# A fused graph layer and expert layer: Pool's row transfers regrouped from fours to threes, and one group's sums moved

## The chip, the core and the metric

The kernel runs on one core of a Trainium2 chip. Its engines are TensorE (PE, matrix products), VectorE (DVE), ScalarE (ACT), GpSimd (Pool) and SyncE (SP, which here issues plain and transposing transfers); 16 DMA engines move the data. The metric is the device time of one execution in microseconds (us), as the median of several runs.

## What is computed

8192 tokens of 128 features in float32 pass a graph layer and a mixture-of-experts layer, both with residuals:

```python
x = x + gnn(layernorm(x), adj, ...)      # 128 graphs of 64 nodes
x = x + ffn(layernorm(x), ...)           # 8 experts, the best 2 of each token

def gnn(x, adj, W_rel, b_rel, W_root, gamma, beta):
    h = layer_norm(x, gamma, beta)
    agg = einsum('bij,bjh->bih', adj, h)
    return x + relu(agg @ W_rel + b_rel + h @ W_root)

def ffn(x, Wg, bg, W1, b1, W2, b2):
    scores = x @ Wg.T + bg
    top, idx = top_k(scores, 2)
    p = softmax(top)                      # two weights for each token
    for e in range(8):
        y = relu(x @ W1[e].T + b1[e]) @ W2[e].T + b2[e]
        out += combine[..., e] * y        # p where e is among the two, else 0
```

## The kernel before

**Tiles and groups.** The 8192 tokens are 64 tiles of 128 (`TILES`), four tiles make a quad (16 quads), and the tiles are split into five groups of 8, 16, 16, 16 and 8 tiles (`GS`). A group goes through these stages: the graph layer and the second norm of its quads, the routing (`route_first` to `route_blocks`: each token's two experts, and for each of its two places the row in a list sorted by expert), the scatter, the expert blocks, the gather, and the weighted sum.

**Scatter (line 354).** Pool sends every tile twice, once for each of the token's two experts, with an indirect transfer of 128 rows into `rows`, in HBM. Group g has 2 x `GS[g]` such transfers.

**Blocks.** The sorted list is worked off in 84 blocks over the five groups (12, 20, 20, 20 and 12, `NB`; first blocks at `P0` = 0, 12, 32, 52, 72). SP loads two blocks (a chunk) with a transposing transfer into `XT`, four chunks deep (line 251). For block p TensorE makes the first layer (`hidden`, lines 1041 to 1043, 12 matmuls), ScalarE its ReLU in high parts (`high_half`, line 849), VectorE the low parts (`low_half`, line 614); TensorE makes the second layer of the block before (`output`, lines 1061 to 1063, 18 matmuls into the one bank `PY`), and ScalarE copies it to `YB` (`y_copy`, line 857), which raises `y_made` by one. The next `output` waits for that copy. SP stores each chunk of `YB` to `yrows` (line 261).

**Gather (line 370) and sum.** When all rows of a group are stored, Pool fetches for every tile its two rows of results with two indirect transfers into `YG`, which holds four quads. VectorE's `combine(n)` (lines 629 and 635) adds quad n's two results with their weights to `X`, and SP stores the quad (`store_out`, line 255).

**What sets the order.** Every engine's stream is written out by hand, in the loops `for p in range(NP)`. Pool's order is scatter 0, scatter 1, gather 0, scatter 2, scatter 3, gather 1, scatter 4, gather 2, gather 3, gather 4. From scatter 1 to gather 3, `pace` holds Pool before every four transfers (two tiles) until `y_made` has a given value; `PACE_S` and `PACE_G` have the first value of a group, and the fours go on by `four * 6 // 5`: over 0, 1, 2, 3, 4, 6, 7, 8 blocks for a group of 16 tiles. Scatter 0 and gather 4 aren't paced. `COMBINE` says after which block's `low_half` VectorE makes a quad's sum, and SP stores it when its own loop is five blocks further. Quads that don't stand there (10 to 15) are summed after the last block. `gather` waits before quad n for the sum of quad n - 4, whose place in `YG` it takes.

**The neighbours.** `START`, `FINISH`, `STATS` and `ROUTE` place the graph layer of later groups, their statistics and their routing among the blocks: the last graph work stands near block 40, the last routing (group 4) at blocks 40 to 45.

Of the kernel before, what the change touches and what calls it, by code (L numbers as in the profile page):

```python
# [64 lines left out]
STATS = {2: 0, 3: 8, 4: 28}  # L65
ROUTE = {2: 15, 3: 26, 4: 40}

PACE_S = {1: 1, 2: 18, 3: 29, 4: 49}
PACE_G = {0: 12, 1: 39, 2: 53, 3: 72}
COMBINE = {0: 29, 1: 31, 2: 50, 3: 53, 4: 56, 5: 59, 6: 67, 7: 69, 8: 72, 9: 74}  # L70


def turns(n, j, ring):

    return len(range(j, n, ring))
# [6 lines left out]
def build(nc, x, adj, wgn, w1, w2, b1, b2, kf, kh, out):  # L82
    ctx = ExitStack()
    with ctx:
# [6 lines left out]
        def sem(name):  # L91
            return ctx.enter_context(nc.semaphore(name))
# [98 lines left out]
        y_done, y_made = sem("y_done"), sem("y_made")  # L191
# [41 lines left out]
        def _(sp):  # L233
            def load_adj(n):
                d = quad(ADJ, n).rearrange("p (t c) -> p t c", c=P)
                s = adj[:, n * GT * 64:(n + 1) * GT * 64].rearrange("p (t c) -> p t c", c=64)
                sp.dma_start(d[0:64, :, 0:64], s[0:64]).then_inc(adj_in[n % 4], 16)
                sp.dma_start(d[64:P, :, 64:P], s[64:P]).then_inc(adj_in[n % 4], 16)
# [14 lines left out]
            def store_out(n):  # L253
                sp.wait_ge(combined, n + 1)
                sp.dma_start(out[:, n * GW:(n + 1) * GW], X[:, n * GW:(n + 1) * GW]).then_inc(out_done, 16)
# [54 lines left out]
            for p in range(NP + 1):  # L310
# [6 lines left out]
                for n in START:  # L317
                    if n >= 10 and p == START[n - 4] + 2:
                        sp.wait_ge(conv_done, n - 3)
                        load_adj(n)  # L320
                for n, at in COMBINE.items():
                    if p == at + 5:
                        store_out(n)
            for n in range(NQ):
                if n not in COMBINE or COMBINE[n] + 5 > NP:
                    store_out(n)
            sp.wait_ge(out_done, NQ * 16)

        @block.gpsimd
        def _(pool):  # L330
            nc.gpsimd.memset(ADJ[:, :], 0.0).then_inc(adj_zero, 1)
            nc.gpsimd.memset(ZERO, 0.0).then_inc(zero_made, 1)
            nc.gpsimd.memset(B2[:, :], 0.0).then_inc(b2_zero, 1)

            def pace(first, four):

                pool.wait_ge(y_made, first + four * 6 // 5)

            def scatter(g):
                pool.wait_ge(slots_made, g + 1)  # L340
                pool.wait_ge(xlo_made, Q0[g + 1])
                pool.wait_ge(xhi_made, Q0[g + 1])
                pool.wait_ge(zero_out[g % 2], 16)
                if g >= 2:

                    for j in range(XR):
                        pool.wait_ge(xb_in[j], 16 * turns(C0[g - 1], j, XR))
                for t in range(GS[g]):
                    if g in PACE_S and t % 2 == 0:
                        pace(PACE_S[g], t // 2)  # L350
                    for k in range(2):
                        col = 2 * T0[g] + k * GS[g] + t
                        src = (g % 2 * TM + t) * 2 * P
                        nc.gpsimd.indirect_dma_start(  # L354
                            rows[g % 2], bass.IndirectOffsetOnAxis(ap=IDX[:, col:col + 1], axis=0),
                            XHL[:, src:src + 2 * P].bitcast(F32), None).then_inc(scattered[g], 16)

            def gather(g):
                for j in range(YR):
                    pool.wait_ge(y_out[j], 16 * turns(C0[g + 1], j, YR))  # L360
                for t in range(GS[g]):
                    n = Q0[g] + t // GT
                    if n >= GR and t % GT == 0:
                        pool.wait_ge(combined, n - GR + 1)
                    if g in PACE_G and t % 2 == 0:
                        pace(PACE_G[g], t // 2)
                    for k in range(2):
                        col = 2 * T0[g] + k * GS[g] + t
                        dst = ((n % GR * GT + t % GT) * 2 + k) * 2 * P
                        nc.gpsimd.indirect_dma_start(  # L370
                            YG[:, dst:dst + 2 * P], None, yrows[g],
                            bass.IndirectOffsetOnAxis(ap=IDX[:, col:col + 1], axis=0)).then_inc(gathered[n], 16)

            scatter(0)
            scatter(1)
            gather(0)
            scatter(2)
            scatter(3)
            gather(1)
            scatter(4)  # L380
            gather(2)
            gather(3)
            gather(4)
            for n in range(NQ):
                pool.wait_ge(gathered[n], 2 * GT * 16)

        @block.vector
        def _(dve):
# [199 lines left out]
            def route_blocks(g):  # L588
                m, b = GS[g], NX[g]
                bef = BEF[:, 0:b * E].rearrange("p (b e) -> p b e", e=E)  # L590
                bep, bel = BEP[:, 0:b], BEL[:, 0:b]

                def ends(at, sums):
                    once(nc.vector.tensor_tensor(bef, KF[0:1, at:at + b].unsqueeze(2).to_broadcast([1, b, E]),
                                                 sums[0:1, :].unsqueeze(1).to_broadcast([1, b, E]), ALU.is_ge))
                ends(K_AT[m] + b, LEND)
                once(nc.vector.tensor_reduce(bel, bef[:, :, 0:E - 1], AXX, ALU.add))
                ends(K_AT[m], PEND)
                once(nc.vector.tensor_reduce(bep, bef[:, :, 0:E - 1], AXX, ALU.add))

                once(nc.vector.tensor_tensor(bel, bel, bep, ALU.subtract))
                once(nc.vector.tensor_tensor(bel, bel, bef[:, :, E - 1], ALU.mult))
                once(nc.vector.tensor_tensor(bep, bep, bel, ALU.add))
                nc.vector.tensor_scalar(BEI[:, X0[g]:X0[g + 1]], bep, float(P), None, ALU.mult).then_inc(experts_made, 1)
                p1 = PR[:, 2 * T0[g]:2 * T0[g] + m]
                dve.wait_ge(ex_made, g + 1)
                once(nc.vector.tensor_scalar(DEN[:, 0:m], EX[:, 0:m], 1.0, None, ALU.add))
                once(nc.vector.reciprocal(p1, DEN[:, 0:m]))
                once(nc.vector.tensor_tensor(PR[:, 2 * T0[g] + m:2 * T0[g] + 2 * m], EX[:, 0:m], p1, ALU.mult))
# [15 lines left out]
            def combine(n):  # L625
                g = group_of(n, Q0)
                dve.wait_ge(gathered[n], 2 * GT * 16)
                parts = YG[:, n % GR * 4 * GW:(n % GR + 1) * 4 * GW].rearrange("p (k b d) -> p k b d", b=2, d=P)
                once(nc.vector.tensor_tensor(parts[:, :, 0, :], parts[:, :, 0, :], parts[:, :, 1, :], ALU.add))  # L629
                for e in range(2):  # L630
                    for k in range(GT):
                        t = n * GT + k
                        y = parts[:, 2 * k + e, 0, :]
                        pr = 2 * T0[g] + e * GS[g] + t - T0[g]
                        ins = nc.vector.scalar_tensor_tensor(tile(X, t), y, PR[:, pr:pr + 1], tile(X, t), ALU.mult, ALU.add)  # L635
                        if e == 0:
                            step(ins)
                    if e == 0:
                        settle()
                ins.then_inc(combined, 1)  # L640
# [72 lines left out]
            for p in range(NP):  # L713
# [30 lines left out]
                for g, at in ROUTE.items():  # L744
# [8 lines left out]
                    if p == at + 5:  # L753
                        route_blocks(g)
                for n, at in COMBINE.items():
                    if p == at:
                        combine(n)
            for n in range(NQ):
                if n not in COMBINE:
                    combine(n)  # L760
# [443 lines left out]
```

## Time and profile before

| | |
|---|---|
| median of 3 runs | 604.7 us (601.39 to 605.14) |
| profiled execution, its own time | 607.14 us |
| its span, first to last instruction | 605.4 us |
| mean granted TensorE clock | 0.817 |
| busy: PE, DVE, ACT, POOL | 67%, 53%, 42%, 42% |
| indirect transfers by Pool | 128 in scatters, 128 in gathers |

Times in the rows are counted in microseconds from the start of the span. Busy time is what an instruction occupied its engine; a matmul's end is modelled, its start isn't. A granted clock of 1.0 is TensorE's full 2.4 GHz, 0.5 is 1.2 GHz. A wait is put down to the instruction whose signal ended it; "remote" is a signal whose sender the profile doesn't see, and "issue" time in which the engine waited for nothing that the profile shows.

### The profile page before, as it was taken

What the parts mean: (1) busy time and instruction counts of PE and PEld (TensorE: products, weight loads), DVE (VectorE), ACT (ScalarE), POOL (GpSimd) and SP (SyncE); (2) the same over time, 40 slices, a digit from 0 to 9 for tenths busy, and PEclk for the clock granted to TensorE, in tenths of its full rate; (3) what the DMA queues carried; (4) which work ended last, traced back from release to release, by engine and by line L of the source; (5) the groups of instructions that cost most, each with busy time, mean ns of one, the idle gap of its engine ahead of it and who ended that gap; (6) DMA issues with size and microseconds to landing.
All of it is one profiled execution on the core that took longest, in us unless ns stands there. A gap on an engine that the chain in (4) does not pass through costs nothing.

```text
span 605.4 us, 10614 instructions
## 1 busy us (share of the span) xinstructions
PE 407.4 (67%) x3339; PEld 336.0 (56%) x3339; DVE 318.9 (53%) x1039; ACT 253.6 (42%) x519; POOL 252.8 (42%) x263
## 2 busy tenths in 40 slices
PE   3897484786868768785694957766667798376500
PEld 3883364576767657663573846654556677255400
DVE  5779398336725844387453355244433277212752
ACT  3778251375857654542363513321323454122200
POOL 2006304555063165525555365467546002545271
PEclk9879568698979979886898687788778799678855
DMA  8941732221834333263253464633567445445442
GB/s 293 350 178 53 245 70 79 75 79 37 203 110 133 84 96 79 77 139 83 69 119 109 122 154 114 184 109 109 149 174 159 124 123 141 143 122 157 122 150 67
DMA packets 88582, 78.45 MB, mean 130 GB/s; under 512 B 57426, under 2 KB 78546, under 8 KB 87892
## 3 DMA queue, kind: packets, MB, share of 16 engines
q1 hardware_dynamic: 78292, 52.60, 30.8%
q0 software_dynamic: 10240, 25.18, 14.4%
q8 instruction: 32, 0.52, 0.4%
q14 instruction: 18, 0.15, 0.1%
HBM read 28.00 MB, written 39.06 MB: 111 GB/s over the span
## 4 chain that ended last, share of the span: by engine, by line
PE 38%; another core or an unknown queue 17%; issue 14%; DVE 13%; ACT 13%; POOL 2%; DMA 2%; ACTq 0%; DVEq 0%; SPq 0%; POOLq 0%
PE PY L1061 10%; PE PH L1041 5%; PE PY L1062 5%; PE PH L1043 5%; PE PH L1042 4%; ACT N L792 3%; ACT HH L849 3%; POOL YG L370 2%; PE PB L958 2%; ACT X L785 2%; PE PY L1063 2%; ACT YB L857 2%; DVE HL L614 2%; ACT N L774 1%
## 5 line engine op out<-in xcount | busy, mean ns | idle before, releaser
L354 POOL DMA_INDIRECT rows<-XHL,IDX x128 | 125.4, 980 | 183.5 <-DVE IDX L586 103.7
L614 DVE SCALAR_TENSOR_TENSOR HL<-PH,HH 128x512 f16<-128x512 f32 (+1 forms) x168 | 108.1, 671 | 171.8 <-ACT HH L849 119.0
L1061 PE MATMUL PY<-W,HH 128*128 x652 | 145.3, 306 | 70.3 <-ACT YB L857 43.4
L370 POOL DMA_INDIRECT YG<-yrows,IDX x128 | 123.1, 962 | 157.0 <-ACT YB L857 97.0
L849 ACT ACTIVATE HH<-PH 128x512 f16<-128x512 f32 (+1 forms) x168 | 93.7, 584 | 114.7 <-remote 58.9
L1062 PE MATMUL PY<-W,HL 128*128 x652 | 136.8, 240 | 0.4 <-issue 0.4
L1061 PEld LDWEIGHTS PY<-W,HH 128*128 128x128 f16 x652 | 71.1, 109 | 93.3 <-issue 80.0
L1041 PE MATMUL PH<-XT,W1H 128*128 128x256 f16 (+1 forms) x396 | 110.8, 283 | 11.8 <-issue 10.8
L1042 PE MATMUL PH<-XT,W1H 128*128 128x256 f16 (+1 forms) x396 | 110.3, 282 | 9.3 <-issue 9.3
L1043 PE MATMUL PH<-XT,W1L 128*128 128x256 f16 (+1 forms) x396 | 110.0, 282 | 7.8 <-issue 7.8
L857 ACT ACTIVATE YB<-PY 128x512 f32<-128x512 f32 x84 | 49.1, 585 | 144.2 <-remote 69.7
L1062 PEld LDWEIGHTS PY<-W,HL 128*128 128x128 f16 x652 | 71.0, 109 | 1.2 <-issue 0.2
L1041 PEld LDWEIGHTS PH<-XT,W1H 128*128 x396 | 43.2, 109 | 25.0 <-issue 16.1
L1043 PEld LDWEIGHTS PH<-XT,W1L 128*128 x396 | 42.8, 108 | 19.6 <-issue 13.3
L1042 PEld LDWEIGHTS PH<-XT,W1H 128*128 x396 | 42.9, 108 | 14.7 <-issue 10.0
L1063 PE MATMUL PY<-B,KH 128*128 x163 | 39.2, 241 | 2.2 <-issue 2.2
L635 DVE SCALAR_TENSOR_TENSOR X<-YG,PR,X 128x128 f32<-128x128 f32 x128 | 36.5, 348 | 1.1
L501 DVE SCALAR_TENSOR_TENSOR XHL<-N,XHL 128x512 f16<-128x512 f32 x16 | 10.8, 689 | 33.7 <-ACT XHL L811 30.8
L785 ACT ACTIVATE X<-X,SHI,SC 128x128 f32<-128x128 f32 x64 | 26.2, 482 | 0.0
L774 ACT ACTIVATE N<-X,SHI,SCI 128x127 f32<-128x127 f32 x52 | 21.3, 484 | 10.7 <-issue 8.9
L629 DVE TENSOR_TENSOR YG<-YG 128x1024 f32<-128x1024 f32 x16 | 19.5, 1217 | 11.8 <-DMA YG<-yrows,IDX 11.8
L966 PE MATMUL PA<-WF,T 128*128 128x128 f32 x96 | 20.7, 300 | 3.7 <-ACT U L804 3.7
(191 smaller groups left out, 498.9 us busy)
## 6 DMA issues: line engine op xcount, KB each, us to landing
yrows<-YB SPq DMA_DIRECT2D x37, 512.0 KB
rows<-XT SPq DMA_DIRECT2D x2, 2496.0 KB, 12.6
YG<-in_w SPq DMA_DIRECT2D x2, 2048.0 KB, 11.9
out<-X SPq DMA_DIRECT2D x16, 256.0 KB
X<-in_x SPq DMA_DIRECT2D x3, 1024.0 KB, 5.7
ADJ<-in_adj SPq DMA_DIRECT2D x32, 64.0 KB
rows<-XHL,IDX POOLq DMA_INDIRECT x128
YG<-yrows,IDX POOLq DMA_INDIRECT x128, 3.0
```

What stands on the lines that cost most here:

```text
L354: nc.gpsimd.indirect_dma_start(rows[g % 2], bass.IndirectOffsetOnAxis(ap=IDX[:, col:col + 1], axis=0), XHL[:, src:src + 2 * P].bitcast(F32 ...
L370: nc.gpsimd.indirect_dma_start(YG[:, dst:dst + 2 * P], None, yrows[g], bass.IndirectOffsetOnAxis(ap=IDX[:, col:col + 1], axis=0)).then_inc ...
L614: nc.vector.scalar_tensor_tensor(layer(HL[:, at:at + 2 * BW], p), layer(PH[p % 2 * 2 + h][:, :], p), 0.0, layer(HH[:, at:at + 2 * BW], p), ...
L785: ins = nc.scalar.activation(tile(X, t), tile(X, t), ACT.Identity, bias=SHI[:, at:at + 1], scale=SC1[:, t:t + 1])
L849: nc.scalar.activation(layer(HH[:, at:at + 2 * BW], p), layer(PH[p % 2 * 2 + h][:, :], p), ACT.Relu).then_inc((hia_made, hib_made)[h], 1)
L857: nc.scalar.mul(YB[:, at:at + 2 * width(p)], PY[:, 0:2 * width(p)], 1.0 / YS).then_inc(y_made, 1)
L1041: nc.tensor.matmul(o, wh, hi, start=True, stop=False)
L1042: nc.tensor.matmul(o, wh, lo, start=False, stop=False)
L1043: last = nc.tensor.matmul(o, wl, hi, start=False, stop=True)
L1061: nc.tensor.matmul(o, HH[:, at:at + P], both, start=c == 0, stop=False, skip_group_check=True)
L1062: nc.tensor.matmul(o[:, 0:P], HL[:, at:at + P], wh, start=False, stop=False, skip_group_check=True)
L1063: last = nc.tensor.matmul(o[:, 0:P], KH[:, H_B2M:H_B2M + P], B2[:, bass.ds(e, P)], start=False, stop=True, skip_group_check=True)
```

## The change

`pace` takes a step size in transfers, and the number of blocks (`blocks`) over which a number of steps (`runs`) is spread. Groups 1 and 2 in the scatter and group 0 in the gather keep fours, six blocks for five. From group 3's scatter on (scatter 3, gather 1, scatter 4, gather 2, gather 3) it is three transfers and one block for each step, and the first blocks of gather 1, scatter 4 and gather 2 are 40, 51 and 57 instead of 39, 49 and 53. The sums of group 2's quads 6 to 9 stand at blocks 71, 74, 76 and 78 instead of 67, 69, 72 and 74.

```diff
-PACE_S = {1: 1, 2: 18, 3: 29, 4: 49}
-PACE_G = {0: 12, 1: 39, 2: 53, 3: 72}
-COMBINE = {0: 29, 1: 31, 2: 50, 3: 53, 4: 56, 5: 59, 6: 67, 7: 69, 8: 72, 9: 74}
+PACE_S = {1: (1, 4, 5, 6), 2: (18, 4, 5, 6), 3: (29, 3, 1, 1), 4: (51, 3, 1, 1)}
+PACE_G = {0: (12, 4, 5, 6), 1: (40, 3, 1, 1), 2: (57, 3, 1, 1), 3: (72, 3, 1, 1)}
+COMBINE = {0: 29, 1: 31, 2: 50, 3: 53, 4: 56, 5: 59, 6: 71, 7: 74, 8: 76, 9: 78}
@@
-            def pace(first, four):
-                pool.wait_ge(y_made, first + four * 6 // 5)
+            def pace(first, size, runs, blocks, n):
+                if n % size == 0:
+                    pool.wait_ge(y_made, first + n // size * blocks // runs)
@@ scatter
-                    if g in PACE_S and t % 2 == 0:
-                        pace(PACE_S[g], t // 2)
                     for k in range(2):
+                        if g in PACE_S:
+                            pace(*PACE_S[g], 2 * t + k)
@@ gather
-                    if g in PACE_G and t % 2 == 0:
-                        pace(PACE_G[g], t // 2)
                     for k in range(2):
+                        if g in PACE_G:
+                            pace(*PACE_G[g], 2 * t + k)
```

## Rows read from the trace of the kernel before

**Rows 1.** The page, busy time of each engine with its share of the span

```profile
PE 407.4 (67%) x3339; PEld 336.0 (56%) x3339; DVE 318.9 (53%) x1039; ACT 253.6 (42%) x519; POOL 252.8 (42%) x263
```

**Rows 2.** The page's groups: line engine op, tiles xcount | busy, mean ns | idle before

```profile
L354 POOL DMA_INDIRECT rows<-XHL,IDX x128 | 125.4, 980 | 183.5 <-DVE IDX L586 103.7
...
L370 POOL DMA_INDIRECT YG<-yrows,IDX x128 | 123.1, 962 | 157.0 <-ACT YB L857 97.0
...
L635 DVE SCALAR_TENSOR_TENSOR X<-YG,PR,X 128x128 f32<-128x128 f32 x128 | 36.5, 348 | 1.1
...
L629 DVE TENSOR_TENSOR YG<-YG 128x1024 f32<-128x1024 f32 x16 | 19.5, 1217 | 11.8 <-DMA YG<-yrows,IDX 11.8
```

**Rows 3.** Waits, 271.1 to 472.8: us in total, times, longest us

```profile
ACT YB L857 <- remote: 47.5, 13, 6.6
POOL YG L370 <- ACT YB L857: 37.6, 11, 9.8
```

**Rows 4.** Windows: us; busy (xcount) of PE, PEld, DVE, ACT, POOL; clock, DMA share, GB/s

```profile
271.10:472.70 201.60, 137.22 (x1114) 109.38 (x1111) 90.05 (x249) 67.53 (x133) 109.48 (x112) 0.80 0.48 127
472.70:506.00 33.30, 31.04 (x317) 25.67 (x318) 18.93 (x38) 17.27 (x31) 0.00 (x0) 0.91 0.46 126
506.00:568.90 62.90, 42.12 (x375) 32.58 (x373) 23.80 (x47) 18.65 (x34) 30.25 (x32) 0.81 0.47 140
568.90:605.40 36.50, 0.00 (x0) 0.00 (x0) 18.19 (x49) 0.38 (x1) 16.55 (x16) 0.53 0.36 112
```

**Rows 5.** Timeline, ScalarE's copies 28, 61, 65, 66, 71, 83: start, us [idle before]

```profile
271.13 0.60 ACT L857 ACTIVATE YB<-PY 128x512 f32<-128x512 f32 x1 [1.97 <-PE PY L1063]
...
472.68 0.60 ACT L857 ACTIVATE YB<-PY 128x512 f32<-128x512 f32 x1 [6.58 <-remote]
...
485.99 0.60 ACT L857 ACTIVATE YB<-PY 128x512 f32<-128x512 f32 x1 [0.83 <-PE PY L1063]
488.74 0.60 ACT L857 ACTIVATE YB<-PY 128x512 f32<-128x512 f32 x1 [0.83 <-PE PY L1063]
...
505.98 0.38 ACT L857 ACTIVATE YB<-PY 128x256 f32<-128x256 f32 x1
...
568.93 0.38 ACT L857 ACTIVATE YB<-PY 128x256 f32<-128x256 f32 x1 [1.15 <-PE PY L1063]
```

**Rows 6.** Timeline, Pool: first, last of a four, next; first, last of eight, next

```profile
312.50 0.96 POOL L354 DMA_INDIRECT rows<-XHL,IDX  x1 [3.78 <-ACT YB L857]
...
316.29 0.96 POOL L354 DMA_INDIRECT rows<-XHL,IDX  x1 [0.30 <-issue]
319.29 0.96 POOL L354 DMA_INDIRECT rows<-XHL,IDX  x1 [2.05 <-ACT YB L857]
...
425.24 0.94 POOL L370 DMA_INDIRECT YG<-yrows,IDX  x1 [2.81 <-ACT YB L857]
...
433.98 0.95 POOL L370 DMA_INDIRECT YG<-yrows,IDX  x1 [0.30 <-issue]
437.77 1.07 POOL L370 DMA_INDIRECT YG<-yrows,IDX  x1 [2.85 <-ACT YB L857]
```

**Rows 7.** Timeline, ScalarE's copies about these two runs of transfers

```profile
311.63 0.60 ACT L857 ACTIVATE YB<-PY 128x512 f32<-128x512 f32 x1 [0.28 <-PE PY L1063]
...
318.42 0.60 ACT L857 ACTIVATE YB<-PY 128x512 f32<-128x512 f32 x1 [2.48 <-remote]
...
428.17 0.60 ACT L857 ACTIVATE YB<-PY 128x512 f32<-128x512 f32 x1 [2.23 <-PE PY L1063]
...
436.91 0.60 ACT L857 ACTIVATE YB<-PY 128x512 f32<-128x512 f32 x1 [3.09 <-remote]
```

**Rows 8.** Timeline, TensorE's matmuls: one `output`'s last; first and last of six

```profile
466.43 0.22 PE L1063 MATMUL PY<-B,KH 128*128 x1
...
518.38 0.27 PE L1041 MATMUL PH<-XT,W1H 128*128 128x256 f16 x1 [1.14 <-issue]
...
524.79 0.37 PE L1043 MATMUL PH<-XT,W1L 128*128 128x256 f16 x1 [1.05 <-issue]
```

## Prediction

> **What bounds the kernel now.** I read the page's engine table first [rows 1]: no engine is full, TensorE is busy 67% and Pool 42%, so the time lies in how engines wait for one another. The windows by stage come next [rows 4]. The main loop's blocks are numbered from 0, and I call the k-th run of ScalarE's line 857 "copy k". Copy 28 starts at 271.13, copy 61 at 472.68, copy 71 at 505.98 and copy 83, the last, at 568.93 [rows 5]. From copy 61 to 71 Pool issues nothing, and ten blocks take 33.3 us, 3.33 each, with a granted clock of 0.91. From copy 28 to 61 Pool issues 112 transfers, and 33 blocks take 201.6 us, 6.11 each. From copy 71 to 83 there are 32 transfers, and twelve blocks take 62.9 us though the last ones are short. So a block with transfers costs about twice one without.
>
> The Pool rows show how [rows 6]. A transfer occupies Pool 0.95 us and the next follows 0.30 later, 1.25 in all; four of them wait for one copy, because `pace` lets them go on `y_made`. The ScalarE rows beside them [rows 7] give one such run, which I call a burst: copy at 311.63, burst from 312.50 (0.87 later) to 316.29 + 0.96 = 317.25, next copy at 318.42, 1.17 after the burst's end, next burst at 319.29. The period is 6.79 us. That copy had waited 2.48 us for a signal whose sender the profile doesn't see ("remote"). Over copies 28 to 61 thirteen copies wait 47.5 us in this way [rows 3]; among the ten blocks without transfers a copy waits for TensorE some 0.83 us, as the two in the middle do [rows 5]. What the copy waits for is TensorE: the longest, 6.58 us, ends at 472.68 [rows 5], though the last matmul of that output, line 1063, started at 466.43 [rows 8], while Pool was in a burst. In a longer burst one sees TensorE itself crawl: from 518.38 to 524.79 it starts six matmuls of `hidden`, 1.28 us apart on the mean, with "issue" as the wait [rows 8], where the stretch without transfers has 317 matmuls in 33.3 us [rows 4]. So while Pool's transfers run, TensorE hardly moves after the first few microseconds, and it is let go about 1 us after the burst.
>
> After copy 83 TensorE does nothing, and 36.5 us go to group 4's 16 gathers, the last sums and the stores [rows 4].
>
> **The change part by part.** Groups 1 and 2 in `scatter` and group 0 in `gather` keep their thresholds: four transfers per step of n // 4 * 6 // 5, as before. They cost nothing.
>
> From group 3's scatter on, every three transfers wait for one more block. Before, 16 tiles went in eight fours on nine blocks, one block in six without any. Now 32 transfers go in eleven bursts on eleven blocks (ten threes and a two), group 4's 16 in six (five threes and a one). Counted over the intervals from copy 28 to copy 71: before, 28 bursts of four and 15 intervals without; now 35 threes, 3 twos, 1 one and 4 without. From copy 71 to 83: before, 8 fours and 4 without; now 10 threes, 1 two, 1 without.
>
> The price of a block with four follows from the sum: 28 bursts = 234.9 (copy 28 to 71) - 15 x 3.33 = 184.9, so 6.60 each. The trace before has no steady bursts of three, so I bound their price. If the block ends when the burst ends, one transfer less takes its 1.25 us off: 6.60 - 1.25 = 5.35. A lower bound comes from merged bursts. When a copy gets through early, as at 428.17, Pool goes on without a pause: eight transfers from 425.24 to 434.93, next copy at 436.91, next burst at 437.77 [rows 6, 7]: 12.53 us for two blocks, which is 1.44 for each of the four transfers beyond 6.79; six would take 9.65, or 4.83 a block. An upper bound is linear: a block's own 3.33 us and (6.60 - 3.33) / 4 = 0.82 per transfer, 5.78 for three. And if the hold lasts the same for any burst, 6.60. I take 5.35, since the copy's 1.17 us after the burst in the plain case says that the burst's end sets it; a two then costs 4.10, a one 3.33.
>
> Sum, copy 28 to 71: 35 x 5.35 + 3 x 4.10 + 3.33 + 4 x 3.33 = 216.2 against 234.9, **-18.7**. Copy 71 to 83: the four without cost (62.9 - 8 x 6.60) / 4 = 2.54; now 10 x 5.35 + 4.10 + 2.54 = 60.1, **-2.8**. Together -21.5.
>
> The sums of group 2 (quads 6 to 9) move from blocks 67, 69, 72, 74 to 71, 74, 76, 78. One costs VectorE at most 1.22 + 8 x 0.35 = 4.0 us [rows 2]. Before, two of the four stood in blocks with transfers and two in free ones; now it is three and one. In a block with transfers VectorE waits anyway while TensorE is held, so the moved one is covered there: I take nothing. Uncovered it costs 4.0, and if it held up the free block before, its going gives back as much. Their stores on SP's queue move with them (block + 5). SP meets them with the sum long done, so the row stores and transposing loads behind them don't wait. In `gather(3)` quad 11 needs sum 7, now at block 74, while its transfers follow copy 73: Pool may wait here up to a microsecond, with the remaining gathers behind it. Group 4's scatter (after copy 55) and group 3's (after copy 38) still end at least seven blocks before SP loads their first rows.
>
> The tail isn't touched: the gathers of group 3 end before copy 83, and quads 10 to 13 are summed after the loop as before.
>
> So the profiled execution's 607.1 us becomes 585.6. It lies 2.4 us over the median of 604.7; against that, 583.2.
>
> **A rule against it.** TensorE's matmuls start 1.28 us apart within a burst [rows 8]. The Trainium skill, "SBUF — State Buffer", section "SBUF: two separate sides", says that engine ports and the DMA side are disjoint, and that TensorE never waits on anyone there. By that rule transfers hold no matmul and their spacing is worth nothing: 604.7. The slow matmuls of the trace speak against taking it so far.
>
> **The rivals.**
> *Nothing but the count matters* (linear): each transfer costs its 0.82 us wherever it stands, the number of transfers and blocks is the same, so the time stays at 604.7. For it: 35 x 5.78 + 3 x 4.97 + 4.15 + 13.3 = 234.7, the old sum. Against it: the copy comes at a fixed 1.17 us after a burst's end, so the block's own work lies under the burst and isn't added. 0.13.
> *The transfers don't hold TensorE*, they only follow it, and something else does (the clock, 0.80 against 0.91 [rows 4]): again 604.7. Against it: the "remote" waits vanish exactly where Pool pauses. 0.07.
> *Each burst holds one block for the same time* (slower): the hold would be a drain of the transfers' queue that doesn't depend on how many there are. Now 50 blocks instead of 36 carry a burst: 39 x 6.60 + 13.3 = 270.7, +35.8; 11 x 6.60 + 2.5 = 75.1, +12.2; in all 652.7. It decides from the price B of a three at which the gain is gone: 45 threes, 4 twos at B - 1.25 and the other intervals' 3.3 + 13.3 + 2.5 against 234.9 + 62.9 give 49 x B = 283.7, B = 5.79. For it: 0.87 + 1.17 us of each period are fixed. Against it: eight transfers hold to 11.7 us after their start, four to 5.9 [rows 6, 7]. 0.14.
> *The forecast*, a three between 4.83 and 5.65: 0.66. 4.83 would want every burst merged; half of them merged is 5.09.
>
> **How the numbers follow.** Each 0.1 us in the price of a three is 4.9 us over 49 bursts, so from 5.09 to 5.65 the forecast's own range is 570 to 598. The two neutral rivals, 0.20, sit at 604.7; a range up to 606 takes them in and leaves out the slow rival and the far low end, 0.18. About 1% is what a measurement here can tell from no change. Faster by more than 1%: 0.66, within: 0.20, slower: 0.14.
>
> **What would show it.** Periods of bursts of three in Pool's rows: near 5.4 (or 10 for two merged) the forecast, 5.8 linear, over 5.9 slower. Copy 28 to 71 near 216 us, copy 71 to 83 near 60, the tail at 36.5. Fewer microseconds of "remote" waits in line 857. The prediction is wrong if the copy no longer follows the burst's end by about 1 us, or if the clock falls in the long stretch without pauses.

## The result, and the profile after

The changed kernel takes 580.75 us (median of 10 runs, 579.02 to 586.12) against 605.65 for the kernel before (10 runs): a ratio of 0.9605, with a 95% interval of 0.9566 to 0.9643. The prediction was 583.2, with a range of 570 to 606. Single runs more than 1.5% above their kernel's fastest are left out of the ratios. The profiled execution has a span of 582.0 us, 23.4 less than the 605.4 before, and a mean granted clock of 0.844 (0.817 before).

The windows by stage of the changed kernel, with the columns of [rows 4]; the stretches begin and end at the same copies (28, 61, 71, 83 and the end):

```profile
271.00:445.30 174.30, 124.35 (x1104) 100.50 (x1105) 90.69 (x258) 67.22 (x132) 92.17 (x95) 0.87 0.52 134
445.30:487.20 41.90, 33.34 (x329) 26.84 (x328) 14.88 (x28) 16.67 (x30) 16.63 (x18) 0.92 0.57 159
487.20:544.80 57.60, 38.60 (x375) 31.86 (x373) 28.41 (x60) 18.29 (x35) 31.34 (x32) 0.85 0.51 151
544.80:582.00 37.20, 0.00 (x0) 0.00 (x0) 17.66 (x47) 0.38 (x1) 17.32 (x16) 0.54 0.35 112
```

Copy 28 starts where it did (271.0). From copy 28 to copy 71 it is now 174.3 + 41.9 = 216.2 us, 18.7 less than before [rows 4]; from copy 71 to 83 57.6, 5.3 less; the tail is 0.7 longer. The stretch up to copy 61 gains 27 us, and the one without transfers before, up to copy 71, which now holds 18 of them, gives back 8.6. TensorE's clock rises from 0.80 to 0.87 in the first.

The copies' waits over the blocks from 28 to 61 (271.0 to 445.4), with the columns of [rows 3]; line 859 is line 857 of before:

```profile
ACT YB L859 <- PE PY L1065: 20.6, 15, 2.4
...
ACT YB L859 <- remote: 18.8, 8, 4.0
```

Thirteen waits of 47.5 us became eight of 18.8. How it looks at Pool, first two threes by themselves, then a pair of them in gather 2, from the timeline of the changed kernel's Pool:

```profile
309.96 0.96 POOL L356 DMA_INDIRECT rows<-XHL,IDX  x1 [3.18 <-ACT YB L859]
...
312.49 0.96 POOL L356 DMA_INDIRECT rows<-XHL,IDX  x1 [0.30 <-issue]
315.32 0.96 POOL L356 DMA_INDIRECT rows<-XHL,IDX  x1 [1.87 <-ACT YB L859]
...
320.55 0.96 POOL L356 DMA_INDIRECT rows<-XHL,IDX  x1 [1.74 <-ACT YB L859]
...
442.38 0.94 POOL L372 DMA_INDIRECT YG<-yrows,IDX  x1 [2.71 <-ACT YB L859]
...
446.18 0.95 POOL L372 DMA_INDIRECT YG<-yrows,IDX  x1 [0.36 <-ACT YB L859]
...
448.68 0.95 POOL L372 DMA_INDIRECT YG<-yrows,IDX  x1 [0.30 <-issue]
452.37 0.95 POOL L372 DMA_INDIRECT YG<-yrows,IDX  x1 [2.74 <-ACT YB L859]
```

and ScalarE's copies at those places:

```profile
314.44 0.60 ACT L859 ACTIVATE YB<-PY 128x512 f32<-128x512 f32 x1 [0.31 <-PE PY L1065]
...
319.67 0.60 ACT L859 ACTIVATE YB<-PY 128x512 f32<-128x512 f32 x1 [3.65 <-remote]
...
441.51 0.60 ACT L859 ACTIVATE YB<-PY 128x512 f32<-128x512 f32 x1 [2.05 <-remote]
...
445.31 0.60 ACT L859 ACTIVATE YB<-PY 128x512 f32<-128x512 f32 x1 [2.23 <-issue]
...
451.51 0.59 ACT L859 ACTIVATE YB<-PY 128x512 f32<-128x512 f32 x1
```

A three by itself has a period of 315.32 - 309.96 = 5.36 us and then 5.23; the copy follows the burst's end by 314.44 - 313.45 = 0.99. In most places, though, the first block's copy gets through early (445.31, 2.93 after the burst's first transfer), Pool goes on at once, and two threes run as a six: 452.37 - 442.38 = 9.99 us for two blocks, with the second copy 1.88 after its end. Between copy 28 and copy 83 there are 17 such sixes, four threes by themselves, two runs of nine, three of two, one of five and one of one.

### The profile page after: what moved, and what is told of

Same layout as the page of the kernel before. It is cut to its first block, busy times and chain, and to the rows that moved or that the text cites. A ratio compares the mean times of both kernels' runs of the same rounds, so it can differ in the third digit from the quotient of the medians.

```text
span 582.0 us, 10609 instructions
## 1 busy us (share of the span) xinstructions
PE 392.9 (68%) x3339; PEld 327.2 (56%) x3339; DVE 318.8 (55%) x1039; ACT 252.9 (43%) x519; POOL 254.2 (44%) x263
## 4 chain that ended last, share of the span: by engine, by line
PE 40%; another core or an unknown queue 20%; DVE 13%; ACT 11%; issue 11%; POOL 3%; DMA 2%; ACTq 0%; SPq 0%; DVEq 0%; POOLq 0%
PE PY L1063 11%; PE PH L1045 5%; PE PY L1064 5%; PE PH L1043 5%; PE PH L1044 4%; ACT N L794 3%; POOL YG L372 3%; ACT HH L851 2%; PE PY L1065 2%; ACT YB L859 2%; DVE HL L616 2%; ACT X L787 2%; PE PB L960 1%; ACT N L776 1%
## 5 line engine op out<-in xcount | busy, mean ns | idle before, releaser
L1063 PE MATMUL PY<-W,HH 128*128 x652 | 143.0, 303 | 70.7 <-ACT YB L859 38.4
L372 POOL DMA_INDIRECT YG<-yrows,IDX x128 | 125.2, 978 | 126.9 <-ACT YB L859 72.5
L1064 PE MATMUL PY<-W,HL 128*128 x652 | 135.1, 238 | 3.0 <-issue 3.0
L1043 PE MATMUL PH<-XT,W1H 128*128 128x256 f16 (+1 forms) x396 | 107.4, 275 | 9.8 <-issue 9.6
L1044 PE MATMUL PH<-XT,W1H 128*128 128x256 f16 (+1 forms) x396 | 106.2, 272 | 4.4 <-issue 4.4
L1045 PE MATMUL PH<-XT,W1L 128*128 128x256 f16 (+1 forms) x396 | 105.8, 272 | 2.5 <-issue 2.4
L1043 PEld LDWEIGHTS PH<-XT,W1H 128*128 x396 | 42.4, 107 | 21.5 <-issue 13.2
L1045 PEld LDWEIGHTS PH<-XT,W1L 128*128 x396 | 41.6, 105 | 10.2 <-issue 5.0
L1044 PEld LDWEIGHTS PH<-XT,W1H 128*128 x396 | 42.0, 106 | 9.2 <-issue 5.2
L1065 PE MATMUL PY<-B,KH 128*128 x163 | 38.6, 237 | 1.6 <-issue 1.6
```

The costliest lines, as they stand in the source:

```text
L372: nc.gpsimd.indirect_dma_start(YG[:, dst:dst + 2 * P], None, yrows[g], bass.IndirectOffsetOnAxis(ap=IDX[:, col:col + 1], axis=0)).then_inc ...
L1043: nc.tensor.matmul(o, wh, hi, start=True, stop=False)
L1044: nc.tensor.matmul(o, wh, lo, start=False, stop=False)
L1045: last = nc.tensor.matmul(o, wl, hi, start=False, stop=True)
L1063: nc.tensor.matmul(o, HH[:, at:at + P], both, start=c == 0, stop=False, skip_group_check=True)
L1064: nc.tensor.matmul(o[:, 0:P], HL[:, at:at + P], wh, start=False, stop=False, skip_group_check=True)
```

## The experiments

All ratios are to the kernel before, measured beside it on the same chip. The stretch from copy 71 to copy 83 (group 3's gathers, twelve blocks) serves as the test bed of several; it takes 57.6 us in the change, and 56.2 in its repetition (the last run of the table). Each stretch is read from one profiled execution.

| run | median us | ratio | interval | copy 28 to 71 | copy 71 to 83 |
|---|---|---|---|---|---|
| threes, sums at the old blocks | 577.4 | 0.965 | 0.959 to 0.971 | 213.4 | 56.0 |
| fours, sums moved | 598.5 | 1.004 | 1.000 to 1.007 | 229.3 | 62.4 |
| twelves every four blocks | 630.2 | 1.057 | two runs, none given | 253.8 | 69.3 |
| eight in three blocks, gather 3 in threes | 568.9 | 0.955 | 0.948 to 0.962 | 204.1 | 55.9 |
| memsets for gather 3 | 560.5 | 0.924 | 0.921 to 0.927 | 217.6 | 37.4 |
| plain transfers by Pool | 561.7 | 0.926 | 0.923 to 0.928 | 217.1 | 38.1 |
| plain transfers by SP | 558.5 | 0.920 | 0.912 to 0.929 | 217.6 | 37.4 |
| half rows by index | 577.1 | 0.951 | 0.945 to 0.957 | 213.9 | 57.3 |
| 24 gathers in twos | 559.7 | 0.935 | 0.929 to 0.941 | 210.5 | 43.7 |
| 12 gathers, one a block | 558.5 | 0.933 | 0.928 to 0.939 | 214.7 | 37.6 |
| eight in three blocks throughout | 564.9 | 0.944 | 0.940 to 0.949 | 202.4 | 54.6 |
| the change again, beside the last | 573.6 | 0.961 | 0.956 to 0.966 | 210.5 | 56.2 |

### Which part of the change: the threes or the sums

```diff
# on the change
-COMBINE = {... 6: 71, 7: 74, 8: 76, 9: 78}
+COMBINE = {... 6: 67, 7: 69, 8: 72, 9: 74}
```

> The change without its second part: transfers in threes, but the sums of quads 6 to 9 back at blocks 67, 69, 72 and 74. Theory A (the spread of the transfers is all of it; a sum is covered wherever it stands): 0.960 of the kernel before, as the change, within 0.005. Rival B (the later sums bring a good part): back by more than 5 us, 0.970 or more.

```diff
# on the kernel before
-COMBINE = {... 6: 67, 7: 69, 8: 72, 9: 74}
+COMBINE = {... 6: 71, 7: 74, 8: 76, 9: 78}
```

> The kernel before with the second part alone: transfers in fours, six blocks for five, and the sums of quads 6 to 9 at blocks 71, 74, 76 and 78. Theory A: no change, 0.995 to 1.005. Rival B: under 0.99.

With the sums put back the ratio is 0.965 (0.959 to 0.971), and the sums alone give 1.004 (1.000 to 1.007). The gain is the threes'. What the moved sums do lies within about half a per cent, and the two runs point opposite ways: 0.965 without them against 0.9605 with them in threes (the intervals overlap), and a small loss in fours.

### Does the spread matter, or only the count

The same three transfers for a block in the mean, bunched:

```diff
-PACE_S = {... 3: (29, 3, 1, 1), 4: (51, 3, 1, 1)}
-PACE_G = {... 1: (40, 3, 1, 1), 2: (57, 3, 1, 1), 3: (72, 3, 1, 1)}
+PACE_S = {... 3: (29, 12, 1, 4), 4: (51, 12, 1, 4)}
+PACE_G = {... 1: (40, 12, 1, 4), 2: (57, 12, 1, 4), 3: (72, 12, 1, 4)}
```

> The same blocks as the change in the mean, three transfers for a block, but let go in twelves every four blocks (the last step of a group of 32 is an eight). Theory A (the block's own work lies under a burst, so what counts is how many blocks have a burst over them): a twelve lay over three blocks and 18.3 us in the trace before, the fourth block then stands free at 3.33, 21.6 us for four blocks where the change takes 20.0 (four of 5.0); over 51 blocks some 18 us more than the change, about 598 us or 0.988 of the kernel before. Linear rival (only the count of transfers matters): as the change, 0.960.

Two runs take 630.0 and 630.4 us, some 6% more than the kernel before beside them (596.5); two more took 640.3 and 641.5. The linear rival is out, and theory A's 598 is far too low. The reading under it was off: the twelve of 18.3 us in the trace before (509.77 to 528.07) had two copies over it, at 514.06 and 527.21, and not three; the one with three (406.62 to 425.24) took 18.6. One twelve of that run, Pool's timeline and ScalarE's:

```profile
371.99 0.95 POOL L372 DMA_INDIRECT YG<-yrows,IDX  x1 [9.82 <-ACT YB L859]
...
385.78 0.95 POOL L372 DMA_INDIRECT YG<-yrows,IDX  x1 [0.30 <-issue]
398.40 0.95 POOL L372 DMA_INDIRECT YG<-yrows,IDX  x1 [11.68 <-ACT YB L859]
```

```profile
374.75 0.60 ACT L859 ACTIVATE YB<-PY 128x512 f32<-128x512 f32 x1 [1.72 <-PE PY L1065]
...
389.09 0.60 ACT L859 ACTIVATE YB<-PY 128x512 f32<-128x512 f32 x1 [6.54 <-remote]
...
392.89 0.60 ACT L859 ACTIVATE YB<-PY 128x512 f32<-128x512 f32 x1 [2.23 <-PE PY L1065]
...
397.06 0.60 ACT L859 ACTIVATE YB<-PY 128x512 f32<-128x512 f32 x1 [1.01 <-PE PY L1065]
```

One copy gets through 2.76 us after the burst began. The next comes at 389.09, 2.36 after its end, 14.3 us later, and two more blocks follow at 3.8 and 4.2 us: 26.4 us for four blocks, where the expectation had 21.6. This burst lets one block through early and one after its end, as a six does; six of the run's nine twelves go like it. The same count spread the other way:

```diff
-PACE_S = {... 3: (29, 3, 1, 1), 4: (51, 3, 1, 1)}
-PACE_G = {... 1: (40, 3, 1, 1), 2: (57, 3, 1, 1), ...}
+PACE_S = {... 3: (29, 1, 8, 3), 4: (53, 1, 8, 3)}
+PACE_G = {... 1: (41, 1, 8, 3), 2: (59, 1, 8, 3), ...}
```

> One wait for each transfer and eight transfers for three blocks in group 3's scatter, gather 1, group 4's scatter and gather 2, so that they reach from copy 28 to copy 69 and only one block of the stretch stays without; gather 3 as in the change. Theory A: three free blocks less at 3.33, each with the fixed 1.60 of a burst block instead, 5 to 7 us under the change: 574 us, 0.949 of the kernel before. Linear rival: as the change, 0.960. If more bursts cost more than the block they cover: slower than the change.

0.955 (0.948 to 0.962). The interval holds both theory A's 0.949 and the linear 0.960, so this run's time alone doesn't decide. The stretch from copy 28 to 71 takes 204.1 us where the change takes 216.2 in its profiled execution and 210.5 in that of its repetition, each on another chip: some 6 to 12 us shorter, where theory A had 5 to 7. The pair of runs on one chip at the end decides.

### What holds TensorE

Group 3's gathers are replaced, all else as in the change (the lines are shortened):

```diff
-nc.gpsimd.indirect_dma_start(YG[:, dst:dst + 2 * P], None, yrows[g], IndirectOffsetOnAxis(IDX[:, col:col + 1], 0))
+nc.gpsimd.memset(YG[:, at:at + 8 * P], 0.0)                                  # memsets
+nc.gpsimd.dma_start(YG[:, dst:dst + 2 * P], yrows[g][m * P:(m + 1) * P, :])  # plain, by Pool
+sp.dma_start(YG[:, dst:dst + 2 * P], yrows[3][m * P:(m + 1) * P, :])         # plain, by SP
+nc.gpsimd.indirect_dma_start(YG[:, dst:dst + P], None, yrows[g].rearrange("r (b d) -> (r b) d", d=P), ...)  # half rows
```

> The change, with each of group 3's 32 gathers replaced by a Pool memset of 128 x 1024 float32 (some 0.9 us by the 128 x 1664 memset's 1.48 us) in the same place and under the same waits, one after the other; nothing is fetched, so the rows of quads 10 to 13 are zeros. Theory A1 (what holds TensorE is the transfers on their way): the stretch from copy 71 to 83 falls from 57.6 us to the twelve blocks' own 30 to 38 us. Rival A2 (Pool being busy holds it): it stays within 5 us of 57.6.

> The change, with group 3's gathers as plain transfers from Pool of the same 128 KB each and without indices; the rows of quads 10 to 13 come from other tokens. A1, if any transfer of Pool's queue holds TensorE: 52 to 60 us from copy 71 to 83. If it is the fetching by index that does: 30 to 40 us.

> The same plain transfers, three for each block, issued by SP on its queue, Pool idle from group 2's gathers to group 4's; again rows of other tokens. If bytes on their way into the SBUF hold TensorE, whichever queue carries them: 50 us or more from copy 71 to 83. If it takes Pool's queue: 30 to 40 us.

> The change, with group 3's gathers by index fetching 512 bytes for each row in place of 1024 (the list of products is read as rows of half the length), so that quads 10 to 13 get wrong halves. If bytes hold TensorE: the stretch from copy 71 to 83 falls by a third or more, under 45 us. If the number of rows or Pool's issue does: 54 to 60 us.

The windows from copy 71 to copy 83, one line for each of these runs in that order, with the columns of [rows 4]:

```profile
485.80:523.20 37.40, 34.18 (x375) 28.54 (x373) 27.69 (x58) 19.65 (x34) 30.27 (x32) 1.00 0.38 123
```

```profile
485.80:523.90 38.10, 34.29 (x375) 28.52 (x373) 27.76 (x58) 19.71 (x35) 17.04 (x32) 1.00 0.78 230
```

```profile
486.40:523.80 37.40, 34.35 (x375) 28.60 (x373) 27.73 (x58) 19.66 (x35) 0.00 (x0) 1.00 0.79 234
```

```profile
479.30:536.60 57.30, 40.04 (x375) 32.20 (x373) 28.26 (x60) 18.36 (x34) 31.00 (x32) 0.85 0.39 117
```

Rival A2 falls: Pool busy for 30.3 us with memsets doesn't hold TensorE, 37.4 us. Theory A1 (the transfers on their way) stands only for some of them. Plain transfers of the same 128 KB, on Pool's queue or SP's, don't hold it: 38.1 and 37.4 us, at 230 GB/s and the full clock, though Pool at times issues seven of them in a row. With half the bytes, but fetched by index, the stretch takes 57.3, as in the change. So it is the transfer by index that holds TensorE, and not its bytes. The 32 of them cost this stretch some 20 us. An estimate from the rows: some 4 of these are slower matmuls, as TensorE's busy time is 38.6 us at a granted clock of 0.85 and 34.2 at 1.00. Why one by index does it, these runs don't show: what Pool writes for it, how it is read, and how the rows are fetched one by one weren't told apart.

What is held can be read more closely in the trace of the kernel before, in the block of copy 61, which waited 6.58 us until 472.68 [rows 5]. Pool's run of eight transfers goes from 461.17 to 470.84. TensorE's rows behind the output's last matmul (466.43 [rows 8]), then ScalarE's and VectorE's:

```profile
466.49 0.27 PE L1041 MATMUL PH<-XT,W1H 128*128 128x256 f16 x1
...
467.69 0.27 PE L1043 MATMUL PH<-XT,W1L 128*128 128x256 f16 x1
473.51 0.37 PE L1061 MATMUL PY<-W,HH 128*128 x1 [5.55 <-ACT YB L857]
```

```profile
465.50 0.60 ACT L849 ACTIVATE HH<-PH 128x512 f16<-128x512 f32 x1 [1.13 <-PE PH L1043]
...
473.17 1.08 ACT L849 ACTIVATE HH<-PH 128x512 f16<-128x512 f32 x2
```

```profile
466.13 0.69 DVE L614 SCALAR_TENSOR_TENSOR HL<-PH,HH 128x512 f16<-128x512 f32 x1 [1.04 <-issue]
```

In the midst of Pool's run TensorE starts all twelve matmuls of the next `hidden`, 0.11 us apart, and then waits 5.55 us for copy 61. So it isn't slow here. What comes late is its signals, by which an engine that waits learns that a matmul is done. The trace records that of the output's last matmul at 472.66, 6.2 us after its start; in the run with plain transfers by Pool it is 0.2 us. The signals of the two halves of `hidden`, started by 467.03 and 467.69, follow at 472.73 and 472.81. Six matmuls take 0.65 us at their spacing and not 0.07, so these had been made before, and ScalarE makes both high parts without a wait. ScalarE's own signal isn't late: its high part ends at 466.10, and VectorE starts on it at 466.13. The four of [rows 7] shows the same: TensorE's three signals come at 318.40, 318.48 and 318.55, for matmuls started at 315.98, 316.58 and 317.23. Far into a long run the starts are late too: the six of [rows 8] come 8.6 us after the first of twelve transfers (509.77). "TensorE is held" stands here for all of this; why its signals are late isn't shown.

### What a burst costs by its length

Group 3's gathers in twos and ones, with what doesn't fit left out:

```diff
-PACE_G = {... 3: (72, 3, 1, 1)}
+PACE_G = {... 3: (72, 2, 1, 1)}   # the first 24 of 32; or (72, 1, 1, 1), the first 12
```

> The change, with group 3's gathers in twos, one for each of blocks 72 to 83; only 24 of the 32 are fetched, so quad 13 is summed from old rows. Copy 71 to 83 takes 37.4 us with no transfer by index and 57.6 with the change. Theory A (a burst block is 1.60 + 1.25 for each transfer): 12 x 4.10 = 49 us. Linear between the two measured ends, 0.63 us for each transfer: 52.5. Theory C (a burst that is over within some 3 us lets its block through at TensorE's own pace): 39 to 44.

> As the run in twos, with one transfer for each of blocks 72 to 83: 12 of 32 fetched, quads 11 to 13 are summed from old rows in part or whole. Theory A gives 2.85 for a block, less than its own work, so the blocks' own 37 us; C: 37 to 40; linear: 45.

The same windows, twos and then ones:

```profile
475.00:518.70 43.70, 36.01 (x375) 29.34 (x373) 28.08 (x59) 18.80 (x34) 22.38 (x23) 0.96 0.56 167
```

```profile
483.00:520.60 37.60, 34.45 (x375) 28.52 (x373) 27.76 (x58) 19.45 (x35) 11.31 (x12) 1.00 0.53 160
```

Twelve ones cost nothing (37.6 against 37.4), 24 transfers in twos 6 us, the 32 as threes 19 to 20, and as fours (before) 25 [rows 4]. That speaks for theory C: the twos' 43.7 lies at the upper end of its 39 to 44, and under A's 49 and the linear 52.5. Pool's and ScalarE's timelines of the twos:

```profile
488.92 0.95 POOL L381 DMA_INDIRECT YG<-yrows,IDX  x1 [2.41 <-ACT YB L870]
490.18 0.94 POOL L381 DMA_INDIRECT YG<-yrows,IDX  x1 [0.31 <-issue]
492.41 0.95 POOL L381 DMA_INDIRECT YG<-yrows,IDX  x1 [1.29 <-ACT YB L870]
...
496.15 0.95 POOL L381 DMA_INDIRECT YG<-yrows,IDX  x1 [1.38 <-ACT YB L870]
```

```profile
491.07 0.60 ACT L870 ACTIVATE YB<-PY 128x512 f32<-128x512 f32 x1 [1.44 <-PE PY L1076]
...
495.28 0.60 ACT L870 ACTIVATE YB<-PY 128x512 f32<-128x512 f32 x1 [1.19 <-PE PY L1076]
```

A two is over after 2.2 us, its block's copy comes 2.1 to 2.9 us after its start, and the periods are 3.5 and 3.7 us, near the 3.1 of a block without transfers (37.4 / 12). Not all ran by themselves. The first three twos ran together as a six, 9.7 us for two blocks (479.24 to 488.92), which is some 3.4 over two free blocks and the largest part of the 6 us. Two pairs further on took 7.4 and 7.7 us for two blocks. What a long burst does to a block, a two by itself is too short to do.

### A version that beats both

```diff
# on the run with eight in three blocks
-PACE_G = {... 3: (72, 3, 1, 1)}
+PACE_G = {... 3: (72, 1, 8, 3)}
```

> Eight transfers for three blocks with a wait for each, as in the run with eight in three, now for group 3's gathers too, up to copy 82. That stretch should gain a little where threes ran as sixes: 1 to 3 us under the run with eight in three before it (0.955), so 0.950 to 0.955 of the kernel before, and faster than the change by 1%. If the gathers behind copy 82 hold up group 4's: the tail after copy 83 is longer by 2 to 4 us and nothing is gained.

> The changed kernel itself on the chip of these runs, as the measure for the even spread: 0.960 of the kernel before, within 0.005.

On one chip the even spread takes 564.9 us (0.944, 0.940 to 0.949) and the change 573.6 (0.961, 0.956 to 0.966): the intervals don't meet, and the medians differ by 1.5%, more than the 1% expected. The windows of its profile, from copy 28 to 71, to 83, and the tail:

```profile
268.80:471.30 202.50, 151.36 (x1432) 125.35 (x1431) 104.34 (x277) 84.00 (x163) 108.47 (x112) 0.89 0.59 147
471.30:525.90 54.60, 39.49 (x375) 31.74 (x372) 28.85 (x60) 18.67 (x34) 31.48 (x31) 0.83 0.53 154
525.90:562.20 36.30, 0.00 (x0) 0.00 (x0) 16.58 (x45) 0.38 (x1) 18.59 (x18) 0.50 0.39 122
```

The last stretch gains 1.6 us over the change's 56.2 on that chip, and the tail isn't longer, so the gathers behind copy 82 hold nothing up.

## Why the prediction was right, and where it wasn't

**The burst's end lets the block go.** Right for threes by themselves: priced at 5.35 us, they took 5.36 and 5.23, and the copy follows the end by 0.99 (1.17 before, for a four). For the sixes, which most threes became, it holds only in part: the first copy comes early, and the second 1.2 to 2.6 us after the end. That the block's own work lies under the burst, the heart of the sum, fits from both sides: the same count bunched costs 6%, spread out further it gains 1.5% over the change. How much of the latter comes from bursts of one or two, which cost a block little, wasn't told apart.

**The sum.** Copy 28 to 71 came out at the 216.2 us that the sum gave, but that is luck: two errors in it cancel, and the repetition took 210.5. Most threes ran merged, at 5.0 a block, nearer to the lower bound of 4.83 than to the 5.35 taken; and the other intervals of the stretch cost more than the sum had for them, by some 10 us. One part of that shows: Pool's first transfer of group 3 starts only at 278.71, after 14.9 us of waiting for its indices from VectorE. For copy 71 to 83 the term was mis-sized: -2.8 was said, -5.3 measured. Of the ten threes there six ran as sixes of 10 us and three as a nine.

**The price of a two** was wrong: 4.10 by the rule of 1.25 for each transfer, 3.5 to 3.7 in the run with twos. For a two by itself the rule doesn't hold, as its block's copy gets through before the burst is over or just after it. Nor does the extrapolation upward, which the twelves' expectation made: the twelve shown covers two blocks, and four blocks take 26.4 us. The linear rival and the slow one (each burst holds a block for the same time) are both excluded by these runs, and so is the third, by which the transfers only follow TensorE: taking those by index away frees it.

**What holds TensorE** was named too widely. "While Pool's transfers run, TensorE hardly moves" is true of transfers by index alone, and of them in the wrong words. In the longest wait that the prediction read, TensorE started the next twelve matmuls 0.11 us apart, and the 6.2 us were those until its signal. The slow starts of [rows 8] are the end of a long run. For the sum it is the same, since the copy waits for the signal; but what the prediction called a stop of TensorE is in the blocks shown a wait of TensorE for the copy, which had itself waited for TensorE's signal.

**The rule against it.** With plain transfers TensorE kept its pace at 230 GB/s. Of these the Trainium skill, "SBUF — State Buffer", section "SBUF: two separate sides", says that the engine ports and the DMA side can't contend, and here the trace agrees. With transfers by index the twelve blocks take 57.3 us against 38.1, whatever the bytes, so the step from that sentence to "their spacing is worth nothing" failed. What the rows show late is TensorE's signals, though, with the matmuls 0.11 us apart in the midst of the transfers; that is no wait at a port of the SBUF, and it doesn't speak against the sentence. What slows the starts far into a long run isn't shown.

**At nothing.** The moved sums, costed at nothing, were 1.004 (1.000 to 1.007) alone, with the kernel before. The microsecond that Pool might wait for sum 7 isn't there: from copy 71 to 83 Pool's waits end with copies alone. The tail, said to be untouched, is 0.7 us longer. The granted clock wasn't in the sum and rose from 0.817 to 0.844; from copy 28 to 61, where the "remote" waits fell from 47.5 to 18.8 us, it rose from 0.80 to 0.87.

## What to carry to other kernels

Where transfers by index run beside a matmul chain, look at what the chain waits for while a run of them is under way (here for signals of matmuls made long before), and give each block as few as the schedule allows: here one a block cost nothing, a two by itself some 0.5 us, three cost 1.7 us a block (20.2 / 12), and twelve at once some 14 us for four blocks (26.4 - 4 x 3.1). Spread them over all blocks that there are, free ones first. A rule fitted on runs of four says nothing of runs of two or twelve: measure the price at the sizes you mean to use.

## What the runs showed that I had not expected

- While transfers by index run, TensorE's signals come late, and in the blocks shown not its matmuls: in one the signal came 6.2 us after the matmul, and the two signals of the twelve matmuls behind it within 0.15 us of it.
- A transfer by index does this and a plain one of the same bytes from the same queue doesn't: 57.6 and 38.1 us for the same twelve blocks. Halving the bytes of those by index changes nothing (57.3).
- Plain transfers moved 230 GB/s beside TensorE at the full granted clock (1.00); by index the same stretch had 151 GB/s and 0.85.
- One transfer by index for each block is free (37.6 against 37.4 us), three aren't.
